# Turning an attention's keys by DMA transposes instead of TensorE transposes, in a one-core decoder layer

## The chip, the core and the metric

The kernel runs on one core of a Trainium2 chip. The core has five engines, each with its own queue of instructions that it takes strictly in order: TensorE (PE; its weight loads are shown as PEld), VectorE (DVE), ScalarE (ACT), GpSimd (POOL) and SyncE (SP), which here only issues DMA transfers. Engines wait for each other on semaphores. The metric is the device time of one execution in microseconds (us); lower is better.

## The reference, cut to what matters

One decoder layer in float32: a state-space mixer, a cross attention and a mixture of experts, each on layer-normalised rows and added to x. There are 8 batches of 256 rows with 512 channels. The part that the change touches is the attention: 32 query heads share 8 key heads of width 16, and the context serves as keys and values.

```python
qh = q.reshape(b, s, KVH, G, D).transpose(0, 2, 3, 1, 4)      # KVH 8, G 4, D 16
kh = k.reshape(b, s, KVH, D).transpose(0, 2, 1, 3)            # k is ctx_512
scores = jnp.einsum('bkgsd,bktd->bkgst', qh, kh) * scale
attn = jax.nn.softmax(scores, axis=-1)
out = jnp.einsum('bkgst,bktd->bkgsd', attn, vh)
x = x + _L0_attn_ref(_layernorm(x), ...)                      # the mixer
x = x + _L0_xattn_ref(_layernorm(x), ctx_512, ctx_512)        # the attention
x = x + _L0_ffn_ref(_layernorm(x), ...)                       # router and experts
```

## The kernel before

The whole layer is one program. A function lays all pieces of work of the mixer and of the attention into numbered steps (`mixer_slots`, `attention_slots`), `whole_order` merges both lists into one order, and each engine walks the same order and issues what of every piece is its own. So an engine's queue is fixed by the steps' numbers. The mixer fills about 40 to 706 us of the span, the attention's own part 706 to 1005 us, and the experts follow from 1027 us. The attention's preparation for batches 0 and 1 lies in the mixer's tail.

An attention block is one batch and has 32 steps (n = 32). In each step stand one `score` (TensorE, keys times queries, one bank of `score_ps`), one `exponent` (ScalarE) and, for the next batch, one `max` (TensorE, queries times keys) with its `max_fold` (VectorE, a maximum over 256 keys); every fourth step has a `product` with the values. The batch ahead is prepared meanwhile. In `attention_slots`, `r = n * (b - 2)` is the first step of the block in which batch b's keys and queries are made:

- `ctx_in`: SP loads the 256 context rows of batch b (128 KB) and waits until they have landed.
- `k_hi` (ScalarE) and `k_lo` (GpSimd) write, for each half t of 128 rows, the float16 high part and rest of the keys into `k_st[t]`, a part of the tile `xbc0`: 8 key heads of 128 columns.
- `k_turn`: TensorE transposes the 8 blocks of 128 x 128 (float16) into one of five PSUM banks (`work_ps`); `k_copy`: VectorE copies the bank into `kT[b % 3]`. Line 538 is the helper that issues all TensorE transposes of the kernel; those of keys read `xbc`, those of queries `xnT` or `xbc`. Line 1203 is the copy.
- `q`, `q_hi`, `q_lo`, `q_dup`, `q_turn`, `q_copy_v`, `q_copy_s` do the same for the queries, in four groups of eight transposes for a batch.
- `max` of batch b starts five steps before the end of that block (LEAD = 5). Its first piece waits for the keys and queries of both halves.
- At the block's end `nmax`, `n_turn`, `n_copy` bring the negated maxima into one tile, and `n_out` (line 1447, SP) sends them with two DMAs into row 48 and row 112 of qT. The first `score` of the next block waits for their landing.
- `v_in`, `attend`, `r_stats`, `r_newton`, `r_xn`, `r_turn`, `r_logit`, `r_store`, `out_in` are values, residual and router; `r_store` and `out_in` are four DMAs a block on SP.

The five `work_ps` banks are dealt out by `shared_banks` in the program's order; a piece that opens a bank waits until its last user has been read.

For batch 0 the keys are turned at steps r + 16 and r + 18, which `whole_order` places where the last batch of the mixer has begun. The weights of the mixer lie in the memory that `kT`, `qT` and others use later; the piece `freed` is where the engines that write there wait until the last z product and the last x_gate are through.

## Time and profile before

| what | before |
|---|---|
| median of three runs | 1470.08 us (1466.26 to 1476.85) |
| the profiled execution | 1476.9 us, span 1475.1 us |
| mean granted TensorE clock | 0.946 of full speed |
| TensorE busy | 1347.9 us, 91% of the span |
| VectorE / ScalarE / GpSimd busy | 871.2 / 724.9 / 584.1 us |
| instructions | 22992 |
| keys' transposes and copies | 128 and 16 |

Busy time is a union of an engine's instructions; matmuls overlap, so a group of eight takes less than eight times one. A row of the timeline gives start, duration, engine, line, operation, output<-inputs, count, and in brackets the engine's idle time ahead of it and what ended it. A row of the chain gives start, duration and the link: it is the succession of works in which each released the next, followed back from the last instruction.

### The profile page before, as it was taken

The numbers are of one execution on the slowest core, as the hardware profiler recorded it, in microseconds if no ns is written. First come the engines' busy times: TensorE is split into PE (matmuls) and PEld (weight loads), VectorE is DVE, ScalarE is ACT, GpSimd is POOL, SyncE is SP. The second block draws the span as 40 slices with busy tenths as digits, with TensorE's granted clock in tenths as the row PEclk, the third lists the DMA queues.
The fourth block names the chain that finished last, engine by engine and source line by source line (L and its number), as shares of the span: only waits on it lengthen the run. The fifth ranks groups of instructions, "written<-read, shape, count | busy, mean of one in ns | idle before, by whom it ended". The sixth has DMA issues, their size and how long they took to land.

```text
span 1475.1 us, 22992 instructions
## 1 busy us (share of the span) xinstructions
PE 1347.9 (91%) x7713; PEld 740.4 (50%) x7713; DVE 871.2 (59%) x1819; ACT 724.9 (49%) x1390; POOL 584.1 (40%) x859
## 2 busy tenths in 40 slices
PE   5689999999999998998788887887999999999997
PEld 4456666666666565654333433333444444444443
DVE  4888887979797978757978788756111111111111
ACT  2576667767666766663676675672111111111110
POOL 2345564555455456664223244343122222222221
PEclk9899999999999999997788897988999999999999
DMA  9000000000000000000211010102343444344322
GB/s 331 12 8 6 6 7 1 12 1 12 1 10 3 8 6 8 16 1 1 96 33 34 34 34 10 51 30 73 114 129 77 109 129 130 57 129 129 58 44 29
DMA packets 40275, 73.00 MB, mean 49 GB/s; under 512 B 18528, under 2 KB 22880, under 8 KB 39136
## 3 DMA queue, kind: packets, MB, share of 16 engines
q1 hardware_dynamic: 30224, 48.10, 9.3%
q0 software_dynamic: 8736, 20.61, 7.6%
q10 hardware_dynamic: 1200, 2.82, 0.5%
q8 instruction: 65, 1.06, 0.3%
q14 instruction: 50, 0.41, 0.1%
HBM read 148.91 MB, written 19.99 MB: 115 GB/s over the span
## 4 chain that ended last, share of the span: by engine, by line
PE 67%; DVE 18%; issue 4%; DMA 4%; ACT 3%; POOL 2%; SPq 0%; POOLq 0%; ACTq 0%; DVEq 0%
PE work_ps L533 12%; PE gate_ps L1513 9%; PE up_ps L1513 9%; PE down_ps L1497 9%; PE work_ps L605 7%; DVE conv L814 6%; PE work_ps L538 4%; PE work_ps L627 3%; PE work_ps L1039 3%; PE mturn_ps L538 2%; DVE maxes L1213 2%; PE decay_ps L1030 2%; PE decay_ps L615 2%; DVE mix L730 2%; DMA x_sb<-x_dram 2%
## 5 line engine op out<-in xcount | busy, mean ns | idle before, releaser
L533 PE MATMUL work_ps<-xnT,w_in 128*128 128x256 f32 (+1 forms) x1216 | 303.1, 394 | 1.3 <-ACT xnT L639 0.8
L730 POOL TENSOR_TENSOR mix<-decay,cbm 128x512 f32<-128x512 f32 x128 | 182.7, 1429 | 214.4 <-ACT decay L725 177.4
L533 PEld LDWEIGHTS work_ps<-xnT,w_in 128*128 128x128 f32 (+1 forms) x1216 | 221.3, 190 | 64.7 <-issue 33.6
L721 ACT ACTIVATE decay<-decay_ps 128x512 f32<-128x512 f32 x256 | 154.0, 602 | 112.6 <-PE decay_ps L615 110.1
L1213 DVE TENSOR_REDUCE maxes<-work_ps 128x2 f32<-128x512 f32 x256 | 167.0, 684 | 51.5 <-PE work_ps L1015 50.2
L1601 POOL DMA_INDIRECT out_dram<-y_out,ids x39 | 61.9, 1586 | 334.5 <-DVE row_w L1565 230.9
L814 DVE SCALAR_TENSOR_TENSOR conv<-raw,conv_w,conv 128x256 f32<-128x256 f32 x240 | 180.1, 755 | 6.9 <-ACT conv L681 1.1
L1111 ACT ACTIVATE prob<-decay_ps 128x512 f32<-128x512 f32 x256 | 143.2, 607 | 79.0 <-PE decay_ps L1030 77.6
L1580 DVE TENSOR_TENSOR act<-gelu,up_ps 128x512 f32<-128x512 f32 x39 | 26.8, 688 | 251.8 <-PE up_ps L1513 251.8
L725 ACT ACTIVATE decay<-decay 128x512 f32<-128x512 f32 x256 | 163.9, 640 | 4.7 <-PE work_ps L533 3.0
L1513 PE MATMUL gate_ps<-w_e,xgT 128*128 x312 | 140.5, 593 | 1.4 <-issue 1.4
L1497 PE MATMUL down_ps<-w_e,actT 128*128 x312 | 140.4, 593 | 0.8 <-ACT actT L1543 0.8
L1513 PE MATMUL up_ps<-w_e,xgT 128*128 x312 | 140.3, 592 | 0.0
L605 PE MATMUL work_ps<-w_out,yz 128*128 128x512 f32 x256 | 130.3, 633 | 4.0 <-DVE yz L872 3.4
L730 DVE TENSOR_TENSOR mix<-decay,cbm 128x512 f32<-128x512 f32 x128 | 97.4, 761 | 39.9 <-PE work_ps L627 24.1
L1030 PE MATMUL decay_ps<-qT,kT 49*128 49x512 f16 x256 | 96.6, 440 | 12.6 <-DMA qT<-nmaxT 8.1
L1015 PE MATMUL work_ps<-kT,qT 48*128 48x256 f16 x512 | 98.1, 314 | 5.0 <-DVE maxes L1213 1.3
L1572 DVE TENSOR_SCALAR y_out<-down_ps,row_w 128x512 f32<-128x512 f32 x39 | 29.3, 751 | 122.6 <-PE down_ps L1497 122.6
L1513 PEld LDWEIGHTS up_ps<-w_e,xgT 128*128 128x128 f32 x312 | 59.3, 190 | 74.6 <-issue 74.6
L627 PE MATMUL work_ps<-mix,xdt 128*32 128x128 f32 x2048 | 84.5, 284 | 7.9 <-DVE mix L730 3.9
L1530 ACT ACTIVATE xgT<-mturn_ps 128x512 f32<-128x512 f32 x39 | 23.3, 597 | 136.8 <-PE mturn_ps L538 136.8
L1039 PE MATMUL work_ps<-prob,v_aug 128*32 128x512 f32 x512 | 80.9, 709 | 9.4 <-DVE maxes L1213 8.7
(270 smaller groups left out, 1919.4 us busy)
## 6 DMA issues: line engine op xcount, KB each, us to landing
w_e<-c_experts_dram SPq DMA_DIRECT2D x39, 3072.0 KB
normed_tokens<-r_xn SPq DMA_DIRECT2D x17, 256.0 KB, 2.2
out_dram<-x_sb SPq DMA_DIRECT2D x17, 256.0 KB, 2.6
x_sb<-x_dram SPq DMA_DIRECT2D x1, 3584.0 KB, 22.2
w_in<-c_w_inT_dram ACTq DMA_DIRECT2D x1, 2560.0 KB, 11.8
w_in<-c_w_inT_dram SPq DMA_DIRECT2D x1, 2048.0 KB, 8.3
w_out<-c_w_outT_dram SPq DMA_DIRECT2D x1, 2048.0 KB, 13.3
RT<-cum_scratch SPq DMA_DIRECT2D x32, 48.0 KB
```

Of the source, the lines that this page charges most:

```text
L533: m = e.matmul(ps[0:width, at:at + L], w_in[:, k, col:col + width], xnT[b % 2][:, k, :], start=(k == 0), stop=(k == KD - 1))
L605: m = e.matmul(work(stage, tile)[:, :], yz[tile % 2][:, ct, :], w_out[:, ct, :], start=(ct == 0), stop=(ct == NCZ - 1))
L627: m = e.matmul(work("y", b, c, hf)[32 * quad:32 * quad + 32, ct * P:(ct + 1) * P], xdt[hf][:, 2 * HG * ct + h, :], mix[(s - 1 + h // HG) % ...
L721: e.activation(decay[s % 5][:, :], decay_ps[s % 3][:, :], ACT.Relu, scale=-1.0).then_inc(piece_done[stage], 1)
L725: e.activation(decay[s % 5][:, :], decay[s % 5][:, :], ACT.Exp, scale=-1.0).then_inc(piece_done[stage], 1)
L730: return e.tensor_tensor(four(mix[s % 5]), four(decay[s % 5]), cb, ALU.mult)
L814: m = e.scalar_tensor_tensor(o, raw[n % 2][:, i, k:k + L], conv_w[:, c, k:k + 1], o, ALU.mult, ALU.add)
L1030: e.matmul(score_ps[s % 3][:, :], kT[b % 3][base:base + PARTS + 1, k, t * P:(t + 1) * P], qT[b % 3][base:base + PARTS + 1, 2 * k:2 * k + 2 ...
L1111: e.activation(prob[s % 12][:, :], score_ps[s % 3][:, :], ACT.Exp, scale=DH ** -0.5).then_inc(piece_done[stage], 1)
L1213: e.reduce_max(maxes[b % 2][:, t, first:first + 2], work("max", b, p)[:, :].rearrange("p (h t) -> p h t", h=2), AX.X).then_inc(piece_done[ ...
L1497: m = e.matmul(down_ps[i % 2][:, :], actT[i % 2][:, k, :], w_e[:, bass.ds(place[i], 1), k, 2 * EH:].rearrange("p o n -> p (o n)"), start=( ...
L1513: m = e.matmul(ps[:, :], xgT[i % 2][:, k, :], w_e[:, bass.ds(place[i], 1), k, off:off + EH].rearrange("p o n -> p (o n)"), start=(k == 0), ...
```

## The change

The keys are now transposed by DMAs on SP's queue, from `k_st[t]` straight into `kT[b % 3]`; the queries stay as they were. `k_turn` and `k_copy` are gone, and `k_flip` takes their place: after `k_lo`, eight transposing DMAs for each half, 16 for a batch, 128 in all. The semaphore `load_k[t]` counts them; the first `max` of a batch waits for both halves, and the next `k_hi` into the same `k_st[t]` for that half. The wait that protects `kT[b % 3]` from being overwritten moves with the write to SP, and SP gets the wait `freed`.

`ctx_in` moves from step r - 12 to r - 18, `k_hi` and `k_lo` from r + 2 and r + 4 to r - 6 and r - 4, and the flips stand at r + 1 and r + 9 (batch 0: r + 16 and r + 18, as the turns did).

```diff
         if b:
-            put(r - 12, ("ctx_in", b))
+            put(r - 18, ("ctx_in", b))
...
             if b:
-                put(r + 2 + 2 * t, ("k_hi", b, t), ("k_lo", b, t))
+                put(r - 6 + 2 * t, ("k_hi", b, t), ("k_lo", b, t))
...
-            put(r + (10 if b else 16) + 2 * t, ("k_turn", b, t))
-            put(r + (10 + 1 if b else 17) + 2 * t, ("k_copy", b, t))
+            put(r + (1 + 8 * t if b else 16 + 2 * t), ("k_flip", b, t))
...
-            elif stage == "k_turn":
-                b, t = key
-                e.wait_ge(*done("k_lo", b, t))
-                m = turned(e, work16(*piece), lambda k: k_st[t][:, k, :, :].rearrange("p a s -> p (a s)"), KVH)
-                m.then_inc(piece_done[stage], 1)
...
                 if p == 0:
-                    e.wait_ge(*done("k_copy", b, 1))
+                    for i in range(TPB):
+                        e.wait_ge(load_k[i], 16 * KVH * (b + 1))
...
                 e.wait_ge(load_ctx, 16 * (b + 1))
                 if b:
-                    e.wait_ge(*done("k_turn", b - 1, t))
+                    e.wait_ge(load_k[t], 16 * KVH * b)
...
-            elif stage == "k_copy":
-                b, t = key
-                e.wait_ge(*done("k_turn", b, t))
-                if b >= 3 and t == 0:
-                    e.wait_ge(*done("score", N_ITEMS * (b - 2) - 1))
-                e.tensor_copy(kT[b % 3][:, :, t * P:(t + 1) * P], work16("k_turn", b, t).rearrange("p (k j) -> p k j", j=P)).then_inc(piece_done[stage], 1)
...
+            elif stage == "freed":
+                e.wait_ge(*done("z", NB - 1, NCZ // 2 - 1, 1))
+                e.wait_ge(*done("x_gate", NB - 1, PAIRS[-1]))
...
+            elif stage == "k_flip":
+                b, t = key
+                e.wait_ge(*done("k_lo", b, t))
+                if b >= 3 and t == 0:
+                    e.wait_ge(*done("score", N_ITEMS * (b - 2) - 1))
+                for k in range(KVH):
+                    e.dma_start(kT[b % 3][:, k, t * P:(t + 1) * P], k_st[t][:, k, :, :].rearrange("p a s -> p (a s)"), transpose=True).then_inc(load_k[t], 16)
```

SP's queue at the start of the attention's preparation, before: the loads of the context for batches 0, 1 and 2, then n_out of batch 0 and the router's first constants (xbc and ctx are the context's buffers, nmaxT the maxima).

```order
L1434 DMA xbc<-ctx_dram 128x2x128 [waits a_init]
L1434 DMA xbc<-ctx_dram 128x2x128 [waits load_ctx]
L1434 DMA ctx<-ctx_dram 128x2x128 [waits load_ctx]
L1447 DMA qT<-nmaxT 1x16x256 [waits n_copy,load_ctx]
L1447 DMA qT<-nmaxT 1x16x256
L1425 DMA w_router<-L_ffn_router_logits_dram 128x4x8 [waits x_add,load_max]
```

The same place of SP's queue now:

```order
L1427 DMA xbc<-ctx_dram 128x2x128 [waits a_init]
L1427 DMA xbc<-ctx_dram 128x2x128 [waits x_gate,z,load_ctx]
L1441 DMA_TRANSPOSE kT<-xbc 128x128 [waits k_lo,load_ctx]
L1441 DMA_TRANSPOSE kT<-xbc 128x128 x7
L1441 DMA_TRANSPOSE kT<-xbc 128x128 [waits k_lo]
L1441 DMA_TRANSPOSE kT<-xbc 128x128 x7
L1441 DMA_TRANSPOSE kT<-xbc 128x128 [waits k_lo]
L1441 DMA_TRANSPOSE kT<-xbc 128x128 x7
L1441 DMA_TRANSPOSE kT<-xbc 128x128 [waits k_lo]
L1441 DMA_TRANSPOSE kT<-xbc 128x128 x7
L1427 DMA ctx<-ctx_dram 128x2x128
L1447 DMA qT<-nmaxT 1x16x256 [waits n_copy,load_ctx]
```

The load of batch 1's context has gained the wait for z and x_gate, and 32 transposes, those of batches 0 and 1, stand between it and batch 2's load.

SP's queue in one attention block of the steady part, now, from one n_out to the next (normed_tokens and out_dram are r_store and out_in):

```order
L1447 DMA qT<-nmaxT 1x16x256
L1441 DMA_TRANSPOSE kT<-xbc 128x128 [waits score,k_lo,load_max]
L1441 DMA_TRANSPOSE kT<-xbc 128x128 x7
L1441 DMA_TRANSPOSE kT<-xbc 128x128 [waits k_lo]
L1441 DMA_TRANSPOSE kT<-xbc 128x128 x7
L1427 DMA ctx<-ctx_dram 128x2x128 [waits k_lo,v_in]
L1462 DMA normed_tokens<-r_xn 128x512 [waits r_xn,load_ctx]
L1462 DMA normed_tokens<-r_xn 128x512 [waits r_xn]
L1455 DMA out_dram<-x_sb 128x512 [waits attend] x2
L1447 DMA qT<-nmaxT 1x16x256 [waits n_copy]
```

Before, no transposes stood between the two, and the context's load came behind the four DMAs of the router and of the output.

TensorE's queue where batch 0's keys and queries are turned and the maxima products begin, as the difference (L627, L615, L582 are the mixer's, L538 with x8 one group of eight transposes, L1015 and L1011 the maxima products):

```order
 L573 MATMUL work_ps<-xbc 128x128
 L538 MATMUL work_ps<-ident,xnT 128x128 x8
+L615 MATMUL decay_ps<-RT,LT 128x512 x2
+L538 MATMUL work_ps<-ident,xnT 128x128 x8
+L627 MATMUL work_ps<-mix,xdt 32x128 x8
+L582 MATMUL work_ps<-xw,b_tok 128x512
+L615 MATMUL decay_ps<-RT,LT 128x512 x2
+L538 MATMUL work_ps<-ident,xbc 128x128 x12
+L627 MATMUL work_ps<-mix,xdt 32x128 x8
+L597 MATMUL work_ps<-ones,squares 128x1
 L538 MATMUL work_ps<-ident,xbc 128x128 x8
 L615 MATMUL decay_ps<-RT,LT 128x512 x2
```

Two groups of eight have gone from ahead of the first maxima product; the order of all else is the same.

## Rows read from the trace of the kernel before

**Rows 1.** The page's first line.

```profile
span 1475.1 us, 22992 instructions
```

**Rows 2.** Busy time (and instructions) by stretches: mixer's tail, one attention block.

```profile
core 0: us, PE busy (x) PEld busy (x) DVE busy (x) ACT busy (x) POOL busy (x), PEclk, DMA share, GB/s
641.00:706.00 65.00, 55.10 (x430) 29.59 (x432) 46.57 (x87) 28.35 (x52) 34.12 (x54) 0.81 0.01 1
779.00:816.50 37.50, 32.28 (x252) 14.90 (x253) 31.27 (x77) 26.88 (x50) 13.15 (x38) 0.82 0.10 33
```

**Rows 3.** The chain's pieces that are the keys' transposes or copies.

```profile
643.16 0.45 PE work_ps L538 x8
...
679.54 0.98 PE work_ps L538 x8
680.54 0.70 DVE kT L1203
681.29 1.04 PE work_ps L538 x8
...
716.09 0.98 PE work_ps L538 x8
717.10 0.69 DVE kT L1203
...
718.98 0.63 DVE kT L1203
...
750.74 0.57 PE work_ps L538 x8
751.34 0.69 DVE kT L1203
...
910.60 0.69 DVE kT L1203
```

**Rows 4.** Groups of instructions by shape, 706 to 968 us: transposes from xbc, keys' copies.

```profile
L538 PE MATMUL work_ps<-ident,xbc 128*128 128x128 f16 x192 | 16.8, 238 | 0.0
...
L1203 DVE COPY kT<-work_ps 128x1024 f16<-128x1024 f16 x12 | 8.2, 686 | 1.3 <-PE work_ps L538 1.1
```

**Rows 5.** TensorE's timeline around the first maxima product, and at a block's start.

```profile
634.63 1.89 PE L533 MATMUL work_ps<-xnT,w_in 128*128 128x256 f32 x8
...
643.00 0.61 PE L538 MATMUL work_ps<-ident,xbc 128*128 128x128 f16 x8
...
647.65 0.64 PE L627 MATMUL work_ps<-mix,xdt 128*32 128x128 f32 x16
649.34 0.40 PE L1015 MATMUL work_ps<-kT,qT 48*128 48x256 f16 x4 [1.04 <-ACT qT L1105]
...
778.91 0.39 PE L1030 MATMUL decay_ps<-qT,kT 49*128 49x512 f16 x1 [2.22 <-DMA qT<-nmaxT]
```

**Rows 6.** SP's queue in one block, its SBUF-to-SBUF issue (ns), and landings (count, KB, us).

```profile
774.58 1.14 SPq L1447 DMA_DIRECT2D qT<-nmaxT  x2
798.62 2.97 SPq L1462 DMA_DIRECT2D normed_tokens<-r_xn  x2
...
802.67 0.40 SPq L1434 DMA_DIRECT2D ctx<-ctx_dram  x1
813.08 2.05 SPq L1447 DMA_DIRECT2D qT<-nmaxT  x2
...
L1447 SPq DMA_DIRECT2D qT<-nmaxT x16: 508/574/1492, 703.4 to 970.2; - x16
...
xbc<-ctx_dram SPq DMA_DIRECT2D x6, 128.0 KB, 2.7
...
qT<-nmaxT SPq DMA_DIRECT2D x16, 8.0 KB, 2.0
```

**Rows 7.** ScalarE's timeline at the same block's start; L1083 and L1084 are k_hi.

```profile
779.33 1.08 ACT L1111 ACTIVATE prob<-decay_ps 128x512 f32<-128x512 f32 x2 [2.01 <-PE decay_ps L1030]
780.30 0.42 ACT L1083 ACTIVATE xbc<-xbc 128x256 f16<-128x256 f32 x1
780.61 0.42 ACT L1084 ACTIVATE xbc<-xbc 128x256 f16<-128x256 f32 x1
```

**Rows 8.** TensorE's timeline, the mixer's small products behind that wait.

```profile
651.15 1.08 PE L627 MATMUL work_ps<-mix,xdt 128*32 128x128 f32 x16
```

More of the change, by code:

```diff
@@ L171, in mixer_slots @@
     return slots
-DMA_ONLY = {"freed", "mixed", "cum_out", "cum_in", "ctx_in", "n_out", "router_in", "first_expert", "r_store", "out_in", "c_weight_out", "keep_warm"}
+DMA_ONLY = {"freed", "mixed", "cum_out", "cum_in", "ctx_in", "n_out", "router_in", "first_expert", "r_store", "out_in", "c_weight_out", "k_flip", "keep_warm"}
 def bank_use(stage, *key):
@@ L188, in bank_use @@
         return ("pv", *group), ("pv_copy", *group)
-    read_by = {"k_turn": "k_copy", "n_turn": "n_copy", "pv_turn": "pv_out", "r_turn": "r_copy", "r_logit": "r_keep", "c_count": "c_slots", "max": "max_fold", "xn_turn": "xn_copy", "dt": "dt_exp", "dt_turn": "dt_tok", "cb": "cb_mask", "x_turn": "xdt", "state": "state_copy",
+    read_by = {"n_turn": "n_copy", "pv_turn": "pv_out", "r_turn": "r_copy", "r_logit": "r_keep", "c_count": "c_slots", "max": "max_fold", "xn_turn": "xn_copy", "dt": "dt_exp", "dt_turn": "dt_tok", "cb": "cb_mask", "x_turn": "xdt", "state": "state_copy",
                "expand": "expand_copy", "carry": "carried", "ones": "rstat"}
@@ L340, in layer_kernel @@
         store_cum, load_ctx, load_max = (semaphore(n) for n in ("store_cum", "load_ctx", "load_max"))
+        load_k = [semaphore(f"load_k{t}") for t in range(TPB)]
         load_cum = [semaphore(f"load_cum{c}") for c in range(TPB)]
```

## The prediction, made before the changed kernel had run

> **What bounds the kernel now.** I read the page first, then the busy time by stretches, then the chain of work that ended last, cut at the stages, and last the rows of single engines. The profiled execution took 1476.9 us, with a span of 1475.1 [rows 1]; the experts' part, from 1027 us on, isn't touched. In the stretch where mixer and attention overlap TensorE is busy 55.1 of 65 us, VectorE 46.6; in one attention block of 37.5 us they are busy 32.3 and 31.3, ScalarE 26.9 [rows 2]. So no engine is full: the block is a net of handovers, and what is taken away pays only where it lies on the chain. The chain of the attention changes engine every few microseconds: TensorE, VectorE's reductions, GpSimd's Newton steps, and at each block's end 2 to 4 us of waiting for the DMA that brings the maxima into qT.
>
> **What is removed.** 16 groups of eight transposes (k_turn) and 16 copies (k_copy). A transpose of this kind has a mean of 238 ns, overlapped to 0.61 us for a group of eight at the higher clock level and 0.98 to 1.04 at the lower; a copy is 0.686 us [rows 3 to 5]. All of it together, if nothing hid any: 16 x 0.7 + 16 x 0.69 = 22 us. That is the upper bound. The lower one is what the chain shows of them. In the mixer's tail TensorE is on the chain nearly throughout: batch 0's two groups shift it by 0.45 (643.16) to 0.61 each, taken as 1.1, and batch 1 shows 0.98 + 0.70 + 1.04, so 2.7: together 3.8 us. In the attention the chain holds a group and two copies of batch 2 (0.98 + 0.69 + 0.63), a group and a copy of batch 3 (0.57 + 0.69), and two more copies, of which 910.60 is the last (0.69 each) [rows 3]: 4.9 us. (Which group is k_turn's is told by the copy behind it.) The other copies and groups of the 12 pairs lie where the chain runs over GpSimd and VectorE's statistics. I take the chain's sum, 8.7, because a freed 0.7 us elsewhere only lengthens a wait.
>
> **What is moved.** k_hi (two ScalarE casts per half, 0.42 us each) and k_lo go from steps 2 and 4 of a block to steps 26 and 28 of the one ahead. At a block's start ScalarE has just sat idle 2.01 us for the DMA of the maxima, and the casts then hold the next exponents back by 0.8 us at a time [rows 7]. At steps 26 to 28 the chain goes over TensorE and VectorE to the maxima, and ScalarE has the DMA's 2 us behind it to catch up. Bounds: nothing, and 6 blocks x 0.8 = 5 us. I take 1 us, near the bound of nothing, since ScalarE leaves the chain in most of these places. ctx_in goes 6 steps earlier; its 2.7 us landing [rows 6] is waited for by SP alone.
>
> **What is added.** 128 DMA transposes on SP's queue, eight for each half, of 32 KB each. No row of before shows one. Their cost for SP, c, is bounded by rows of its own queue: an ordinary load 0.40 us, and the one transfer from SBUF to SBUF, qT from nmaxT, 0.51 / 0.57 / 1.49 us (least, median, most) [rows 6]. I take 0.57, the median of the row nearest in kind, and for the landing of the last one 2.0 us, that row's own. Two places depend on c.
>
> *The start.* SP may now load ctx of batch 1 only when the last z product is through, because kT lies over weights still in use: 634.63 + 1.89 = 636.5. It then waits for the landing, 2.7 us: 639.2. Then 16 transposes of batch 0 and 2.0 us: 639.2 + 9.1 + 2.0 = 650.3. The first maxima product, which all of TensorE's queue stands behind (the mixer's last products too), began at 649.34 after 1.04 us of waiting for a copy, and would be reached 1.1 us sooner [rows 5], at 648.2. So 2.1 us of stall are given back. Behind it ScalarE's k_hi of batch 1 waits for the same transfers, and behind that the mixer's decays; it is the same stall, not a second one. With c = 0.40 there is none; with c = 1.49 it is 639.2 + 23.8 + 2.0 - 648.2 = 16.8 us.
>
> *The blocks.* SP works in order: n_out and its landing (774.58 to 778.91, 4.3 us), the two stores and two copies (2.97 + about 0.9), ctx_in with its landing (0.40 + 2.7) [rows 5, 6], 11.3 in all of a block of 38.5 (813.08 - 774.58). There is room for (38.5 - 11.3) / 16 = 1.7 us for each transpose before n_out is late. At 0.57 they take 9.1 us and have landed by 778.9 + 9.1 + 2.0 = 790; the batch's first maxima product stands 27 of 32 steps into the block, at about 778.9 + 32.5 = 811.4, 21 us later. Cost: nothing. The cover is that distance.
>
> [...]
>
> **Sum.** -8.7 (chain) - 1 (casts) + 2.1 (start) = -7.6 us. From the profiled execution: 1476.9 - 7.6 = 1469.3. That execution is 6.8 us above the median of the runs shown, 1470.1, which gives **1462.5 us**, half a per cent less. About 1%, 14.7 us, is what a measurement of this kernel can tell from no change (its three runs spread over 10.6 us).
>
> **Rivals.**
> *A, the gain carries in full.* TensorE, VectorE and ScalarE are each busy 70 to 85% of a block, so a handover freed in one place could move everything behind it. For it: transposes also hold one of five PSUM banks and VectorE's reductions are what frees them. Against it: 2 of 3 copies are off the chain. -22 - 5 + 2 = -25: 1445. Over 1% it needs six tenths of that.
> *B, the start eats it.* c between 1.0 and 1.7: the stall is 9 to 20 us there, the blocks hold. 1470 - 9.7 + (9 to 20) = 1469 to 1480.
> *C, SP is full: slower.* If one transpose holds SP (or the rings behind it) for more than 1.7 us, it is late in each of 6 blocks. n_out, the DMA that already ends every block, then stands behind transposes. At 2.3 us, four times the row: start 639.2 + 36.8 + 2 - 648.2 = 29.8; blocks 6 x 16 x (2.3 - 1.7) = 58; less 9.7: +78, 1548. It turns at c = 1.7, where start alone gives +20 - 9.7 = +10. For it: nothing bounds c from above but an unlike row. Against it: no issue on this queue took over 1.49.
> [...]
> [...]
> *E, no change by the freed banks.* The five banks are dealt out anew over 16 users less; a wait for another reader may take the place of the one removed. 1470.
>
> **How the numbers follow.** Forecast (-3 to -14) 0.42; A 0.15; B 0.14; C 0.15; D 0.08; E 0.06. A is faster by over 1%; C, and half of D, are slower by over 1%. Faster 0.15, within 1% 0.66, slower 0.19. The range takes in half of A, and of C the part near its turning point: 1449 to 1495. The likeliest case's own range is 1456 to 1467.
>
> **What would show it.** Right: 16 groups on the transposes' line on SP, each issue near 0.57 us; batch 0's last one landing near 650; the first maxima product waiting for a DMA into kT for about 2 us, and no other wait for kT; blocks of 37 to 38 us from n_out to n_out. Wrong: issues over 1 us; waits of TensorE or ScalarE for kT in the blocks; n_out issued late behind transposes; TensorE's rows between 650 and 665 at double length; blocks that haven't shrunk though no wait is new, where it is the chain's sum that doesn't carry over.

## The result, and the profile after

| | median us | lowest to highest | runs | profiled execution | its span | its granted clock |
|---|---|---|---|---|---|---|
| before | 1473.46 | 1466.26 to 1477.63 | 4 | 1476.9 | 1475.1 | 0.946 |
| after | 1497.06 | 1486.53 to 1507.84 | 4 | 1495.08 | 1493.3 | 0.934 |

The ratio is 1.0182, with a 95% interval of 1.0148 to 1.0217: the kernel has become 1.8% slower. The prediction was 1462.5 us, half a per cent faster, in a range from 1449 to 1495. The median is 2 us above the range, and 35 above the forecast. (Of the kernel before there were many more runs beside the experiments below, 91 in all, with a median of 1470 and a mean granted clock of 0.951. Times of experiments are given by their ratio to the runs of before on the same chip, and 1% is taken as 14.7 us; the quotient of two medians can differ from such a ratio by 0.2%, here 1.0160 for 1.0182. Single executions that took over 1.5% longer than the fastest of their kernel are left out of ratios and tables.)

The page of after: its first line (as [rows 1]), the busy time of the engines, the granted clock in 40 slices, the DMA packets, and the transposes in the list of DMA issues.

```profile
span 1493.3 us, 22830 instructions
...
PE 1350.5 (90%) x7585; PEld 733.7 (49%) x7585; DVE 863.2 (58%) x1803; ACT 725.3 (49%) x1390; POOL 584.2 (39%) x859
...
PEclk9799999999999999976787997887999999999999
...
DMA packets 60754, 77.20 MB, mean 52 GB/s; under 512 B 39008, under 2 KB 43360, under 8 KB 59616
...
kT<-xbc SPq DMA_TRANSPOSE x128, 2.4
```

Of 60,754 packets 20,479 are new (before: 40,275), 160 for each transpose of 32 KB. Apart from the second slice, the slices with a clock of 6 to 8 tenths are the end of the mixer and the attention; the rest of the kernel is at 9.

Where the time went is told by the busy time by stretches: the mixer's tail up to where the first n_out has just gone (before: [rows 2], 641 to 706), the attention from the first n_out to the eighth, and the experts.

```profile
641.00:719.50 78.50, 56.27 (x401) 28.50 (x398) 45.89 (x84) 30.57 (x57) 35.23 (x56) 0.72 0.07 16
716.88:986.02 269.14, 218.11 (x1552) 92.83 (x1550) 205.91 (x510) 176.72 (x329) 86.03 (x215) 0.80 0.18 52
...
1045.04:1493.00 447.96, 436.51 (x1244) 207.93 (x1244) 64.99 (x154) 69.58 (x117) 96.52 (x74) 0.99 0.36 94
```

The same two later stretches of before:

```profile
703.43:969.63 266.20, 219.19 (x1646) 98.93 (x1646) 212.49 (x522) 177.59 (x332) 86.29 (x216) 0.82 0.12 40
...
1027.03:1475.00 447.97, 436.51 (x1244) 207.91 (x1244) 65.03 (x154) 69.52 (x117) 96.39 (x74) 0.99 0.37 94
```

The experts take the same time to 0.01 us. The first n_out is 13.45 us later (716.88 for 703.43). The attention has become 2.9 us longer, though TensorE has 94 instructions less there and VectorE 12, and what stands between it and the experts 1.6 us longer: that is 18.0 us between the two profiled executions. A stretch of one execution says less than the medians, though. The profiled execution of e2 below, whose row this is, takes 255.5 us for the attention's stretch where before takes 266.2, with the same pieces and the same waits for the banks; and the seventeen kernels here whose start is that of before have the first n_out between 697.6 and 706.4 us.

```profile
716.37:971.90 255.53, 211.15 (x1648) 93.92 (x1646) 211.82 (x522) 176.91 (x333) 86.40 (x216) 0.85 0.12 42
```

The start is seen in three views. SP's queue (start, duration, operation, count), which answers [rows 6]:

```profile
616.11 21.68 SPq L1427 DMA_DIRECT2D xbc<-ctx_dram  x2
639.52 42.00 SPq L1441 DMA_TRANSPOSE kT<-xbc  x32
681.57 0.58 SPq L1427 DMA_DIRECT2D ctx<-ctx_dram  x1
...
786.14 1.16 SPq L1447 DMA_DIRECT2D qT<-nmaxT  x2
788.58 21.23 SPq L1441 DMA_TRANSPOSE kT<-xbc  x16
809.92 0.53 SPq L1427 DMA_DIRECT2D ctx<-ctx_dram  x1
```

The context has landed and the first transpose goes out at 639.52. Then SP issues 32 in 42.0 us, one every 1.31 us; in a block it is 16 in 21.2. The line of the transposes alone: the issues' least, median and longest duration in ns, first and last start, then who waited for them, and their time from issue to landing.

```profile
L1441 SPq DMA_TRANSPOSE kT<-xbc x128: 1100/1232/2432, 639.5 to 933.0; - x128
...
  PE work_ps L1011: 12.7, 1
  ACT xbc L1079: 8.9, 2
...
DMA to landing us min/median/max: 2.2/2.4/11.9
```

TensorE's timeline (as [rows 5] and [rows 8]):

```profile
635.44 1.89 PE L533 MATMUL work_ps<-xnT,w_in 128*128 128x256 f32 x8
...
648.30 0.64 PE L627 MATMUL work_ps<-mix,xdt 128*32 128x128 f32 x16
661.64 0.61 PE L1011 MATMUL work_ps<-kT,qT 48*128 48x256 f16 x4 [12.69 <-issue]
...
663.00 1.08 PE L627 MATMUL work_ps<-mix,xdt 128*32 128x128 f32 x16
664.01 3.78 PE L605 MATMUL work_ps<-w_out,yz 128*128 128x512 f32 x4
```

Batch 0's sixteenth transpose goes out at 639.52 + 15 x 1.31 = 659.2 and lands 2.4 us later, at 661.6. At 661.64 the first maxima product begins, after 12.69 us of waiting (TensorE was through with what stands ahead of it at 648.95), where before it waited 1.04 [rows 5]. The timeline puts the wait down to "issue"; that it is the transposes is told by the line of the transposes above, which has it as 12.7. And the casts of batch 1 wait with it, as ScalarE's timeline has it:

```profile
661.52 0.42 ACT L1079 ACTIVATE xbc<-xbc 128x256 f16<-128x256 f32 x1 [8.46 <-DMA kT<-xbc]
```

Behind the stall the output product takes 3.78 us; at the same place it took 2.77 before:

```profile
652.16 2.77 PE L605 MATMUL work_ps<-w_out,yz 128*128 128x512 f32 x4
```

In the attention nobody waits for kT any more. TensorE's waits for the DMA that brings the maxima (its weight loads, then its products: us in total, times, longest), after:

```profile
PEld decay_ps L1026 <- DMA qT<-nmaxT: 6.1, 6, 2.5
...
PE decay_ps L1026 <- DMA qT<-nmaxT: 4.2, 5, 2.0
```

They were 9.8 and 8.1 us before. So n_out isn't late behind transposes, and still the stretch hasn't shrunk. TensorE's busy time in it hasn't either, with 94 instructions less (218.1 for 219.2 us), and its idle time is longer (51.0 for 47.0).

### The profile page after: what moved, and what is told of

Same layout as the page of the kernel before. It is cut to its first block, busy times and chain, and to the rows that moved or that the text cites. A ratio compares the mean times of both kernels' runs of the same rounds, so it can differ in the third digit from the quotient of the medians.

```text
span 1493.3 us, 22830 instructions
## 1 busy us (share of the span) xinstructions
PE 1350.5 (90%) x7585; PEld 733.7 (49%) x7585; DVE 863.2 (58%) x1803; ACT 725.3 (49%) x1390; POOL 584.2 (39%) x859
## 2 busy tenths in 40 slices
DMA packets 60754, 77.20 MB, mean 52 GB/s; under 512 B 39008, under 2 KB 43360, under 8 KB 59616
## 4 chain that ended last, share of the span: by engine, by line
PE 65%; DVE 18%; issue 6%; DMA 4%; POOL 3%; ACT 3%; SPq 1%; POOLq 0%; ACTq 0%; DVEq 0%
PE work_ps L533 12%; PE gate_ps L1513 9%; PE up_ps L1513 9%; PE down_ps L1497 9%; PE work_ps L605 7%; DVE conv L814 6%; PE work_ps L538 3%; PE work_ps L627 3%; DVE maxes L1203 3%; PE work_ps L1035 2%; PE mturn_ps L538 2%; PE decay_ps L1026 2%; PE decay_ps L615 2%; DVE mix L730 2%; DMA x_sb<-x_dram 2%
## 5 line engine op out<-in xcount | busy, mean ns | idle before, releaser
L1580 DVE TENSOR_TENSOR act<-gelu,up_ps 128x512 f32<-128x512 f32 x39 | 26.8, 687 | 252.0 <-PE up_ps L1513 252.0
L1011 PE MATMUL work_ps<-kT,qT 48*128 48x256 f16 x512 | 100.2, 319 | 19.4 <-issue 14.4
L627 PE MATMUL work_ps<-mix,xdt 128*32 128x128 f32 x2048 | 84.6, 284 | 8.5 <-DVE mix L730 3.9
L1035 PE MATMUL work_ps<-prob,v_aug 128*32 128x512 f32 x512 | 85.8, 749 | 1.1 <-ACT prob L1107 0.7
```

The source lines that it names most:

```text
L627: m = e.matmul(work("y", b, c, hf)[32 * quad:32 * quad + 32, ct * P:(ct + 1) * P], xdt[hf][:, 2 * HG * ct + h, :], mix[(s - 1 + h // HG) % ...
```

## The experiments

Two things were to be told apart first: the start, where the stall is plain, and the blocks, where instructions are gone and the time hasn't followed. In the tables below, the interval is that of the ratio to before; the clock is the mean granted clock of the kernel's runs (before: 0.951).

### One half of the change each

The steps and the transposes of after for some batches (e1: batches 2 to 7; e2: 0 and 1, with b < 2 in the first line), those of before for the others:

```diff
+FLIPPED = lambda b: b >= 2
...
-            put(r - 18, ("ctx_in", b))
+            put(r - (18 if FLIPPED(b) else 12), ("ctx_in", b))
...
-                put(r - 6 + 2 * t, ("k_hi", b, t), ("k_lo", b, t))
+                put(r + (-6 if FLIPPED(b) else 2) + 2 * t, ("k_hi", b, t), ("k_lo", b, t))
...
+            if FLIPPED(b):
-            put(r + (1 + 8 * t if b else 16 + 2 * t), ("k_flip", b, t))
+                put(r + (1 + 8 * t if b else 16 + 2 * t), ("k_flip", b, t))
+            if not FLIPPED(b):
+                put(r + (10 if b else 16) + 2 * t, ("k_turn", b, t))
+                put(r + (10 + 1 if b else 17) + 2 * t, ("k_copy", b, t))
```

> Batches 0 and 1 are turned by TensorE at their old steps, batches 2 to 7 by DMA at the new ones. Theory S (start): the loss is the 12.7 us for which TensorE waits at the first maxima product for batch 0's sixteen transposes of 1.31 us each, and the blocks neither gain nor lose much. Then this comes within 5 us of the kernel before (about 1473), no wait for kT anywhere. Rival B (blocks): transposes on SP's queue, or what moved with them, slow every block. Then it stays 8 us or more above the kernel before, 1482 to 1490. If the gain forecast for the blocks is real and was only hidden, it is 5 to 8 us below before.

> Only batches 0 and 1 are turned by DMA, batches 2 to 7 by TensorE at their old steps. Theory S: the whole stall of 12 to 13 us is here, less some 2 us for the groups gone in the mixer's tail, so 1483 to 1487 against 1473 before. Rival B: the loss of the changed kernel sits in the blocks, and this is within 5 us of before (which could only be if the stall at the start were absorbed later).

Before, with nothing but the moved steps of batches 2 to 7:

```diff
-            put(r - 12, ("ctx_in", b))
+            put(r - (18 if b >= 2 else 12), ("ctx_in", b))
...
-                put(r + 2 + 2 * t, ("k_hi", b, t), ("k_lo", b, t))
+                put(r + (-6 if b >= 2 else 2) + 2 * t, ("k_hi", b, t), ("k_lo", b, t))
```

> The kernel before, all keys turned by TensorE, but ctx_in 6 steps and k_hi and k_lo 8 steps earlier for batches 2 to 7, as the changed kernel has them. The prediction's term for this was -1 us, bounds 0 to -5. Rival M (the move costs): ScalarE's casts at steps 26 and 28 hold back the exponents ahead of the block's last maxima, +3 us or more (1476 and up). Otherwise 1468 to 1474.

Before, with k_turn and k_copy of batches 3 to 7 left out (kT keeps old contents):

```diff
+            if b < 3:
-            put(r + (10 if b else 16) + 2 * t, ("k_turn", b, t))
+                put(r + (10 if b else 16) + 2 * t, ("k_turn", b, t))
-            put(r + (10 + 1 if b else 17) + 2 * t, ("k_copy", b, t))
+                put(r + (10 + 1 if b else 17) + 2 * t, ("k_copy", b, t))
```

> The kernel before, with the keys' transposes and copies of batches 3 to 7 left out and nothing in their place (kT keeps older keys, so only the time means something). It measures what taking them away is worth with no price at all: five of eight batches. The chain's sum forecast 0.7 to 2.3 us a batch, some 3 to 5 us in all: 1468 to 1470. If freed work in the blocks is worth its full 1.4 us a half: 14 us, 1459. If TensorE's clock gives it back, or the waits only grow longer: 0, 1471 to 1475.

| kernel | median us (runs) | ratio, 95% | clock |
|---|---|---|---|
| e1, batches 2 to 7 by DMA | 1476.20 (10) | 1.0045, 1.0016 to 1.0074 | 0.945 |
| e2, batches 0 and 1 by DMA | 1482.83 (4) | 1.0091, 1.0061 to 1.0122 | 0.945 |
| e3, moved steps alone | 1471.74 (10) | 1.0027, 1.0000 to 1.0055 | 0.947 |
| e4, no turns, batches 3 to 7 | 1475.25 (9) | 1.0026, 0.9993 to 1.0060 | 0.947 |

The start alone costs 13.4 us (e2, 9 to 18), and its profile has the same wait of 12.7 us of the first maxima product. The other half costs too: 6.6 us (e1). The moved casts are no gain of 1 us but, if anything, a cost of 4 (0 to 8). And e4, which only leaves work out, isn't faster: ten groups of transposes and ten copies gone, and the time is the same or 0.6% up. So something takes the removal's gain back that no transfer has to do with, and the granted clock is lower in all four.

### Is it TensorE's amount of work that sets the clock?

If TensorE gets a lower clock because it has less to do, then idle work must bring it back. e5 is e1 with TensorE's transposes of batches 2 to 7 put back, into a bank that nobody reads (without the copies); e6 is before with six idle 128x512 products ahead of the wait that opens a block, e7 the same on e1 (many is a tile of ones, seen as 128x512):

```diff
-            if not FLIPPED(b):
+            if True:
                 put(r + (10 if b else 16) + 2 * t, ("k_turn", b, t))
```

```diff
+                e.wait_ge(*(done("exponent", s - 3) if s >= 3 else done("bound", NS_STEPS - 1)))
                 if s % N_ITEMS == 0:
+                    if b >= 2:
+                        for _ in range(6):
+                            e.matmul(score_ps[s % 3][:, :], m_ones[:, :], many, start=True, stop=True)
                     e.wait_ge(load_max, 32 * (b + 1))
...
-                e.wait_ge(*(done("exponent", s - 3) if s >= 3 else done("bound", NS_STEPS - 1)))
```

> Batches 2 to 7 are turned by DMA, and TensorE does its transposes of them too, into a bank that nobody reads; only VectorE's copies are gone. Taking the transposes of five batches away with nothing in their place brought nothing (1476.2 against 1470.6 before), and the mean granted clock was lower with it (0.945 against 0.952). Theory C (clock): the clock falls when TensorE has less to do, and takes the gain back. Then this, with TensorE's work restored, is at 0.950 or more and 3 to 6 us below the kernel that turns batches 2 to 7 by DMA alone (1476.2): 1470 to 1473. Rival W (waits only): the transposes sat in waits all along; TensorE's doing them again costs nothing and brings nothing, 1475 to 1477, clock as there.

> The kernel before, with six bf16 products of 128x512 on constant ones put ahead of the first score of batches 2 to 7, in the 2 us for which TensorE waits for the maxima's DMA; nothing else changes. Theory C: the clock is held up over the wait, and the same instructions behind it run faster: mean clock up by 0.003 or more, 3 to 8 us below before. Rival W: no effect on the clock's mean; 0 to +5 us where the six products outlast the wait.

> Batches 2 to 7 by DMA, batches 0 and 1 by TensorE, and the same six idle products in each of six block ends. Theory C: the clock of the kernel with late flips (0.945) comes back to 0.950, 1476 falls to 1468 to 1471, at or below the kernel before. Rival W: 1476 or more.

e8 is before with the copies of batches 3 to 7 left out and their transposes kept; the bank is free again when the transposes are through:

```diff
+    if stage == "k_turn" and key[0] >= 3:
+        return (stage, *key), (stage, *key)
...
+            if b < 3:
-            put(r + (10 + 1 if b else 17) + 2 * t, ("k_copy", b, t))
+                put(r + (10 + 1 if b else 17) + 2 * t, ("k_copy", b, t))
```

> The kernel before with the keys' copies of batches 3 to 7 left out and the transposes kept (kT keeps older keys, only the time means something). Leaving out both brought +5 us with a lower clock. Theory C: without the loss of TensorE's work the clock stays at 0.951 and the copies' part of the gain shows, 1466 to 1469 (10 copies of 0.69 us, 3 of the chain's copies among them). Rival W: the same as before within 2 us, and a clock of 0.945 would say that TensorE's work is not what the clock goes by.

| kernel | median us (runs) | ratio, 95% | clock |
|---|---|---|---|
| e5, e1 and idle transposes | 1484.46 (9) | 1.0104, 1.0074 to 1.0134 | 0.941 |
| e6, before and 6 products a block | 1475.12 (10) | 1.0041, 1.0008 to 1.0075 | 0.949 |
| e7, e1 and 6 products a block | 1495.54 (4) | 1.0198, 1.0128 to 1.0267 | 0.931 |
| e8, copies left out | 1498.68 (4) | 1.0193, 1.0128 to 1.0259 | 0.931 |

With TensorE's work back (e5) the clock isn't; products into the block's wait (e6, e7) give no clock and cost time. That theory has fallen. e8 is the surprise: TensorE has exactly the instructions of before, VectorE ten copies less, and the kernel is 1.9% slower. Of the 23.9 us between the two profiled executions 20.4 are in the attention, the same stretch as above, and 3.8 between it and the experts:

```profile
703.47:990.05 286.58, 240.35 (x1646) 110.02 (x1646) 206.09 (x512) 177.51 (x332) 86.33 (x216) 0.76 0.11 38
```

The first n_out goes out at 703.47 as before (703.43), and TensorE's 1646 instructions take 286.6 us at a clock of 0.76 where they took 266.2 at 0.82. TensorE's idle time is the same (46.2 and 47.0 us): its products themselves take longer. Two neighbouring stretches of 20 us show how that begins. e8, and below it before:

```profile
736.50:757.00 20.50, 15.05 (x136) 6.25 (x136) 17.26 (x45) 14.94 (x31) 9.20 (x23) 0.98 0.01 2
757.00:778.00 21.00, 19.61 (x116) 10.64 (x117) 9.99 (x24) 11.83 (x22) 1.23 (x2) 0.61 0.17 57
```

```profile
736.50:757.00 20.50, 16.12 (x128) 6.39 (x128) 16.00 (x37) 14.31 (x30) 7.56 (x16) 0.83 0.01 2
757.00:778.00 21.00, 17.40 (x144) 8.78 (x141) 15.71 (x40) 14.36 (x25) 2.87 (x8) 0.92 0.18 59
```

In the first e8 gets ahead (136 products for 128), at a clock of 0.98 against 0.83: it reaches the transposes of r_xn 2.05 us sooner. In the second its clock is 0.61 against 0.92 and the lead is gone. On TensorE's timeline of e8 its work turns slow behind a wait of 1.83 us and stays so from 757.55 to 773.3, at a granted clock of 0.50 (1.00 from there to 777.8):

```profile
757.55 1.09 PE L541 MATMUL work_ps<-ident,r_xn 128*128 128x128 f32 x4 [1.83 <-ACT r_xn L1134]
...
764.10 1.09 PE L541 MATMUL work_ps<-ident,r_xn 128*128 128x128 f32 x4
...
770.46 1.94 PE L1043 MATMUL work_ps<-prob,v_aug 128*32 128x512 f32 x8
...
773.30 0.39 PE L1034 MATMUL decay_ps<-qT,kT 49*128 49x512 f16 x1
```

before, where it turns slow behind a wait of 1.24 us and is fast again by 763.5 (granted clock 0.56 from 759.60 to 763.47, 1.00 from there to 771):

```profile
759.60 1.09 PE L538 MATMUL work_ps<-ident,r_xn 128*128 128x128 f32 x4 [1.24 <-ACT r_xn L1130]
...
764.71 0.63 PE L538 MATMUL work_ps<-ident,r_xn 128*128 128x128 f32 x4
...
768.28 1.06 PE L1039 MATMUL work_ps<-prob,v_aug 128*32 128x512 f32 x8
```

### Work spread evenly over the blocks

Here an idle product stands ahead of every score of batches 2 to 7, on before (e9: one of 128x512 as in the diff; e10: two; e14: one of 128x256) and on three of the slower kernels (e11: e8, e12: e1, e13: e4). If the clock is what they lack, and filling raises it, they come down to e9.

```diff
                 e.wait_ge(*(done("exponent", s - 3) if s >= 3 else done("bound", NS_STEPS - 1)))
+                if b >= 2:
+                    for _ in range(1):
+                        e.matmul(score_ps[s % 3][:, :], m_ones[:, :], many, start=True, stop=True)
```

> The kernel before with one idle bf16 product of 128x512 ahead of each of the 192 scores of batches 2 to 7 (behind the wait for the bank, so it also delays the score). It has so far been seen that leaving out five batches' copies alone cost 28 us with the very same instructions on TensorE, all of it in attention blocks whose granted clock fell from 0.82 to 0.76. Theory P (pattern): the attention lies where the clock's level is decided by short idle stretches, and dense work would hold it high. Then the blocks' clock rises over 0.9 and, at the high level, 192 x 0.21 us = 41 us of idle products are about paid for: 1465 to 1490. Rival: the clock doesn't rise, and the products cost 192 x 0.21 to 0.43 us in full, 1510 to 1550.

> The same with two idle products ahead of each score. Theory P: the clock is near full in the blocks, the time is the sum of the work: 1490 to 1520. Rival: clock as before, 1550 to 1630.

> The kernel before with an idle product half as wide (128x256) ahead of each score from batch 2 on. Theory P: part of the clock's gain at half the price, 1472 to 1482 and a clock of 0.957 to 0.963; it would have to raise the clock as much as the whole one to come under the kernel before.

> The copies of batches 3 to 7 left out (kT keeps older keys), transposes kept, and one idle product ahead of each score from batch 2 on. Without idle products that edit cost 28 us. With them the kernel before takes 1488.0 with a clock of 0.965. Theory P (the loss was the clock's level alone): the two are now alike, 1482 to 1490, clock 0.963 or more. Rival Q (banks: the new dealing out of the five banks makes waits of its own): the loss stays, 1505 or more.

> Batches 2 to 7 turned by DMA, batches 0 and 1 by TensorE, one idle product ahead of each score from batch 2 on. Against 1488.0: if the DMA transposes are free in the blocks and the clock is held, 1480 to 1488, as with the transposes and copies left out. If SP's queue (21 us of issues a block) delays something, 1492 or more.

> Transposes and copies of batches 3 to 7 both left out (kT keeps older keys), one idle product ahead of each score from batch 2 on. With the clock held, the forecast's term for them can show: some 5 of the 8 batches, by the chain's sum 3 to 5 us under the 1488.0 of the kernel before with the same idle products, at most 14. If it is 1486 to 1490, the freed work was never on the path; if over 1490, taking it out costs by itself.

| kernel | median us (runs) | ratio, 95% | clock |
|---|---|---|---|
| e9, one product | 1488.04 (4) | 1.0112, 1.0066 to 1.0159 | 0.968 |
| e10, two | 1513.78 (4) | 1.0320, 1.0264 to 1.0377 | 0.970 |
| e14, half a product | 1483.97 (9) | 1.0085, 1.0057 to 1.0113 | 0.961 |
| e11, one on e8 | 1499.11 (4) | 1.0198, 1.0158 to 1.0239 | 0.959 |
| e12, one on e1 | 1496.38 (4) | 1.0211, 1.0152 to 1.0270 | 0.955 |
| e13, one on e4 | 1504.86 (4) | 1.0246, 1.0184 to 1.0307 | 0.955 |

Even filling does raise the clock (0.951 to 0.968, and 0.931 to 0.959 on e8), and it costs more than it brings: the best of them is 0.85% slower. On e8 it costs nothing (1.0193 and 1.0198), on e1 and e4 1.7 and 2.2%. None comes down to e9: they are 0.9% (e11), 1.0% (e12) and 1.3% (e13) above it, 13, 14 and 20 us. e11's 1499 lies between what the two theories said of it. But their clock hasn't come up to e9's either: it is 0.009 (e11) and 0.0125 (e12, e13) below. Among the executions of one kernel 0.01 of clock goes with 8 to 12 us (straight lines through the nine or ten executions of e1, e3 to e6 and e15 to e18 have 7.7 to 12.0), so the clock covers most of the difference. With the filling as without it, these kernels get a lower clock than the kernel they are compared with, and the amount of TensorE's work isn't the reason.

### The dealing of the banks

What e1, e4, e5, e8 and the change have in common is the list of those who use the five shared PSUM banks: where k_turn and k_copy are gone or changed, the later users are dealt other banks, and some of them wait for another reader. (That was rival E of the prediction.) So the list was held fixed. e15 is before with its copies of batches 3 to 7 kept in place but cut to 16 columns of one head; e16 cuts the transposes too, to one of eight:

```diff
-                e.tensor_copy(kT[b % 3][:, :, t * P:(t + 1) * P], work16("k_turn", b, t).rearrange("p (k j) -> p k j", j=P)).then_inc(piece_done[stage], 1)
+                ks = slice(0, KVH if b < 3 else 1)
+                js = slice(0, P if b < 3 else 16)
+                e.tensor_copy(kT[b % 3][:, ks, t * P:(t + 1) * P][:, :, js], work16("k_turn", b, t).rearrange("p (k j) -> p k j", j=P)[:, ks, js]).then_inc(piece_done[stage], 1)
```

and in e16 besides:

```diff
-                m = turned(e, work16(*piece), lambda k: k_st[t][:, k, :, :].rearrange("p a s -> p (a s)"), KVH)
+                m = turned(e, work16(*piece), lambda k: k_st[t][:, k, :, :].rearrange("p a s -> p (a s)"), KVH if b < 3 else 1)
```

> The kernel before, but the keys' copies of batches 3 to 7 move 16 columns of one head only (kT keeps older keys for the rest): every instruction, wait and bank is as before, only ten copies are some 0.5 us shorter. Leaving these copies out altogether cost 28 us. Theory Q (banks): that loss came of the five banks being dealt out anew, not of VectorE's having less to do; then this is within 3 us of before or faster, 1464 to 1471, clock 0.949 or more. Theory P (pattern of work): less work on VectorE in the blocks is enough to bring the clock down, 1480 or more.

> As the last, and TensorE turns one of eight key heads in batches 3 to 7 (seven of eight transposes gone, each group's wait and bank kept). Theory Q: the removal's worth shows, 3 to 14 us under before, 1456 to 1466. Theory P: 1476 or more, clock 0.945 or less, as when both were left out.

e17 is e1, and e18 the changed kernel, with the banks dealt as if k_turn and k_copy were still there; they are struck from the order afterwards, and a wait for one of them becomes the wait for the reader before it in that bank:

```diff
-    ORDER, MIXER = whole_order()
+    DEALT, MIXER = whole_order()
+    gone = lambda piece: piece[0] in ("k_turn", "k_copy") and FLIPPED(piece[1])
+    ORDER = [piece for piece in DEALT if not gone(piece)]
...
-        work_bank, work_after = shared_banks(ORDER, 5, bank_use)
+        work_bank, opened = shared_banks(DEALT, 5, bank_use)
+        work_after = {}
+        for piece, reader in opened.items():
+            while reader is not None and gone(reader):
+                reader = opened.get(("k_turn", *reader[1:]))
+            if reader is not None and not gone(piece):
+                work_after[piece] = reader
```

> Batches 2 to 7 turned by DMA, batches 0 and 1 by TensorE, and the five banks dealt out as in the kernel before (the keys' turns keep their place in the dealing, no piece waits for them). The same with the banks dealt anew took 1476.2. Theory Q: 1460 to 1468, under before. Theory P: 1474 or more.

> The changed kernel whole, with the banks dealt out as in the kernel before. It took 1497.1, of which 12.7 are the wait at the first maxima product. Theory Q: that wait alone is left, less what the removal brings, 1474 to 1484. Theory P: 1490 or more, with a clock below 0.940.

| kernel | median us (runs) | ratio, 95% | clock | its pair, dealt anew |
|---|---|---|---|---|
| e15, short copies | 1469.52 (10) | 0.9990, 0.9966 to 1.0014 | 0.951 | e8: 1.0193 |
| e16, short copies and transposes | 1467.17 (10) | 0.9974, 0.9948 to 1.0000 | 0.949 | e4: 1.0026 |
| e17, batches 2 to 7 by DMA | 1466.86 (10) | 0.9980, 0.9953 to 1.0006 | 0.948 | e1: 1.0045 |
| e18, the whole change | 1489.08 (10) | 1.0099, 1.0069 to 1.0129 | 0.937 | after: 1.0182 |

In each of the four pairs the one with the dealing of before is faster: by 2.0% (e15), 0.5% (e16), 0.65% (e17) and 0.8% (e18), which is 30, 8, 10 and 12 us. Put together from the intervals of the two ratios, an estimate, each of the last three is uncertain by 6 to 7 us, so 8 and 10 are just clear of nothing. The first two pairs also differ a little in the work that is left; in the last two the order of the pieces is the same, and nothing but the banks and their waits differs. e18 itself came out between what the two theories had said of it, 1474 to 1484 and 1490 or more. The attention's stretch of e15, of e17 with its pair e1, and of e18:

```profile
702.71:959.24 256.53, 210.96 (x1646) 93.13 (x1646) 207.27 (x522) 176.11 (x332) 86.31 (x216) 0.85 0.12 42
```

```profile
697.64:953.28 255.64, 211.28 (x1550) 90.78 (x1550) 205.66 (x510) 175.79 (x328) 85.68 (x215) 0.82 0.19 54
...
700.64:967.40 266.76, 217.56 (x1550) 91.59 (x1550) 205.24 (x510) 175.36 (x328) 86.07 (x215) 0.82 0.18 52
```

```profile
715.60:982.63 267.03, 218.57 (x1552) 94.40 (x1550) 206.38 (x510) 175.65 (x328) 86.05 (x215) 0.79 0.19 52
```

e15 has e8's 1646 products and takes 256.5 us for them where e8 takes 286.6, with TensorE idle for 45.6 and 46.2 us: the difference is all in the products' own time. In the pair of e17 and e1 it is in both: 11.1 us, of which 6.3 are TensorE's busy time and 4.8 its idle time. e17 has the transposes on SP's queue in all of its blocks and no cost of them can be seen (1466.9, where e16 with neither transposes nor DMAs in their place has 1467.2). e18 starts its blocks at 715.60 as late as the changed kernel (716.88), 18.0 us behind e17; 11.6 of them are the longer wait (12.66 for 1.04 us). The profiled executions are the fastest of e17's ten and the slowest of e18's, so they show more than the medians do. Those of e18 and of the changed kernel are only 1.4 us apart in their spans: that piece is seen in the runs' times alone.

With these the path from before to after has three pieces that add up by construction: before to e17 -0.2% (-2.9 us: the removal, the casts, and the DMA transposes of batches 2 to 7), e17 to e18 +1.19% (+17.5 us: batches 0 and 1 by DMA, the start), e18 to after +0.83% (+12.2 us: the banks dealt anew); together +26.8 us, 1.82%. By the same estimate the first is uncertain by 4 us, the second by 6, the third by 7.

## Why the prediction was wrong

**The bound, and what is removed.** "What is taken away pays only where it lies on the chain" was right, and the size agrees. For the five batches from 3 on the prediction's chain had 0.57 + 0.69 and two more copies, 2.6 us; e16, which takes most of it away (its copies take 0.15 us for 0.69), is 3.8 us faster (0 to 7.6). In full its shortened groups and copies would be worth about 11, an estimate from 10 x 0.54 and seven eighths of 10 x 0.7, and that is excluded: rival A (a gain in full, 1445) has fallen.

**What is moved.** Forecast -1 us within 0 and -5. Measured +4 (e3, 0 to 8): no gain, and at the median the sign was wrong. The bounds had left out that the casts could cost something where they are moved to.

**The price of a transpose, c: the step that failed first.** It was taken as 0.57 us, by the one other transfer from SBUF to SBUF, with 0.40 and 1.49 as bounds. It measured 1.23 for the issue and 1.31 from one to the next, near the upper bound. All else of the start's working held within a us: the context was forecast to have landed at 639.2 (639.52), the last transfer to land 2.0 us after its issue (2.4), the product to be due at 648.2 (TensorE was there at 648.95). With 1.31 in its place the same sum gives 639.2 + 16 x 1.31 + 2.4 - 648.2 = 14.4 us of stall, where 12.69 were seen, and 2.1 were forecast. Most of the difference is that the sixteenth transpose goes out after fifteen intervals, not sixteen, and that TensorE was there 0.75 us later. This is rival B, and its mechanism was right in each point: "the start eats it". Its time was not. 1470 - 9.7 + 14.4 = 1475, while e18 measured 1489. e2, which has the start alone, fits: -3.8 + 14.4 = 10.6, measured 13.4 (9 to 18). And what the prediction held against a high price, that no issue on this queue took over 1.49 us, was misread. One load of before held it for 4.29:

```profile
14.51 4.29 SPq L957 DMA_DIRECT2D x_sb<-x_dram  x1
```

**The stall and the clock (D in the chances: a lower clock behind a longer stall, 0.08).** Part of it was there. Up to the first n_out after took 13.45 us more, of which the longer wait is 12.69 - 1.04 = 11.65. The other 1.8 come on top, where 3.8 us were to be gained: TensorE's 401 instructions of that stretch were busy 56.27 us, 1.2 us more than 430 before, at a granted clock of 0.72 for 0.81 [rows 2], and the output product behind the stall took 3.78 us for 2.77. 1 us is seen in that one row, 5.6 at most in the stretch, and which part of these the stall itself causes is not shown. From the first maxima product to the first n_out the three kernels with the stall (after, e18, e2) take 55.2 to 55.3 us, the seventeen without it 50.5 to 55.0, though these still have batch 1's transposes by TensorE there. e18 is 17.5 us above e17, give or take 6, which isn't clear of the 13.4 that the start costs in e2. The clock of its blocks is lower (0.79 for 0.82 in the profiled executions, 0.937 for 0.948 as a mean of all runs); whether a later start does that is open.

**The blocks on SP's queue.** Right. With c = 1.31 a block's 16 transposes take 21.0 us, and the limit of 1.7 us for each wasn't reached: nobody in the attention waits for kT, TensorE's waits for the maxima have even become shorter (6.1 for 9.8 us), and e17 has no measurable cost. Rival C has fallen.

**The banks (rival E): the step that failed second.** The prediction knew the mechanism, "a wait for another reader may take the place of the one removed", and gave it 1470, no change. It costs 10 to 12 us in the two clean pairs (uncertain by 6 to 7), 8 in e4 and e16, and 30 in e8 and e15. The sum had nothing for it, and the sentence on what is wrong "where it is the chain's sum that doesn't carry over" named the sign of it in the profile: blocks that haven't shrunk with no wait new. But it isn't the chain's sum that failed: with the dealing kept it carries over, as far as 3 us can be told from nothing. Of the 34.4 us between the forecast (-7.6) and the result (+26.8), 19 are the start's, 12 the banks' and 3 the rest's.

How the dealing does it is not settled. What is shown is its trace: in e8 and e15 the same 1646 products at a clock of 0.76 or 0.85. In the two clean pairs the clock isn't all of it: its means are 0.945 and 0.948 (e1, e17), 0.934 and 0.937 (after, e18), and at 8 to 12 us for 0.01 that is 2 to 5 of the 10 and 12 us. Longer pauses of TensorE aren't it in e8 and e15: they are 46.2 and 45.6 us in sum. The obvious way would be tighter waits. But counted in the order of the pieces, from step 64 on, the steps between a bank's last reader and its next user are not fewer after the change: 69 users come one step behind the reader and 97 two, where it was 81 and 105 (e8: 73 and 113). Worked out piece by piece from the kernels, every wait for a bank from the attention's step 0 on that has changed is now for a piece that stands earlier in the order: 42 waits in the changed kernel and in e1, 20 in e8, and none is tighter. In e8 that is four waits a block, and the products take 30 us longer than in e15. It isn't the numbers of the banks either: e2 deals them out anew too, but each of its users from step 0 on waits for the same piece as before, and it shows no cost beside the start's. So what the dealing changes is that some waits are looser; e17 and e18 have twelve looser ones too, and e17 isn't slower for it. Which of them matter, and whether the waits of before are lucky ones among many or the new ones unlucky, was not tried.

**The chances.** Slower by over 1% had 0.19, and within 1% had 0.66. Each of B and D had a chance alone, and E no change; the result is B, a part of D and E together. That two or three of the rivals could hold at once had no case of its own.

Nothing here beats the kernel before by more than can be measured. e17, with only batches 2 to 7 by DMA and the old dealing, is at 0.9980, with an interval that takes in 1.

## What to carry to other kernels

Before an operation that the trace doesn't have is put on a queue sixteen times in a row ahead of something that all wait for, take the unlike row only as a lower bound, and ask at what price the slack is gone: here it was 0.57 us of price for 2 us of slack, and the last bound had already said 17. Where removing a user of a shared pool deals out the others anew, that is a change of its own, even where it only loosens waits, and may be larger than what was removed (here 12.2 us in e18's pair, for 3.8 that e16's removal brings); keep the dealing fixed (shrink the user instead of removing it, or deal first and strike it out afterwards) and measure the two apart. The chain of waits priced the removal well (2.6 us, measured 3.8); it can't see a change of clock (0.85 in e15, 0.76 in e8).

## What the runs showed of the hardware that was not expected

- A DMA transpose of 128x128 two-byte elements from SBUF to SBUF holds SP's queue for 1.23 us (1.10 to 2.43), one every 1.31, and lands 2.4 us after its issue (2.2 to 11.9; all over 5 us are of the eight that were issued right behind the load of the first expert's weights). That is 32 KB in 1.31 us, 25 GB/s, and 160 packets each.
- The time of this kernel goes with TensorE's granted clock in the attention. The same block (from the fourth n_out to the next, with as many instructions on every engine and the same waits for the banks) in before and in e2:

```profile
813.08:852.90 39.82, 33.40 (x252) 16.06 (x252) 28.33 (x68) 26.62 (x52) 10.42 (x24) 0.83 0.09 31
```

```profile
819.97:852.78 32.81, 28.40 (x252) 13.35 (x252) 28.44 (x68) 26.39 (x52) 10.43 (x24) 0.95 0.11 38
```

  39.82 us at 0.83, 32.81 at 0.95. Among the runs of one kernel, 0.01 of mean clock goes with 8 to 12 us where there are nine or ten of them (14.5 in e14).
- Idle products raise that clock (one of 128x512 ahead of each score: 0.951 to 0.968) and cost more than it gives back (+1.1%).
- Ten copies less on VectorE made the kernel 1.9% slower (e8), with the banks dealt anew; the same copies cut short, with every bank and wait kept, made no difference (e15). TensorE is idle no longer in e8 than before (46.2 and 47.0 us in the attention); its products take longer, at a clock of 0.76.
